# A weight fold with one buffer per pair and 128 moving columns, and weight rounding moved into the first attention

## What was changed

The fold's operands come as one array of 128 x 1984 floats a pair, with the block matrix of W_kr already laid out with its zeros in it. Each of the 8 pairs has a buffer of its own, in FAB, P, MID and WOW, so no load waits for PE. The a2 and N products stream 128 columns (both heads' columns) where they streamed 64, and the copies take the quarters that are wanted. The key transposes come in four groups of four batches, in the last turns. The order of the steps in a turn changes. The feed-forward weights are loaded into WOW after the fold; ACT sums them after the second and third turn of attention (b = 1 and b = 2) and rounds them after b = 4 and b = 5; DVE's four passes come after b = 12 to 15. The weights of five of the eight expert rooms are loaded once the rounding is done and the rows of attention are stored; the other three at the end of the fold. The diff without the lines that name and lay out things:

```diff
@@ -30,6 +30,7 @@
 NW = 8
 WOWN = NW - 3
 WROW = 2 * 2 * 2 * FE + 2 * D
+FOLD = 2 * D + 2 * DC + 2 * D + 512 + CQ + 128
 XW = D + E
 YR = B * S + CAP
 
...
@@ -93,10 +94,7 @@
         xn = sb("xn", [128, 2, D])
         xnT = sb("xnT", [128, 2, 2, 128])
 
-        FAB = sb("FAB", [128, (NW - WOWN) * WROW])
-        FA = FAB[:, 0:2 * 1152].rearrange("p (u n) -> p u n", u=2)
-        FB = FAB[:, 2 * 1152:2 * (1152 + 768)].rearrange("p (u n) -> p u n", u=2)
-        KB = sb("KB", [128, 2, 128])
+        FAB = sb("FAB", [128, 2 * FOLD])
         A1 = sb("A1", [KC, 2, 2, 128])
         A2 = sb("A2", [128, 2, 2, 64])
 
...
@@ -141,8 +139,13 @@
         XGT = sb("XGT", [128, 2, 2, 128])
         WOW = sb("WOW", [128, WOWN * WROW])
 
-        rooms = [WOW[:, r * WROW:(r + 1) * WROW] for r in range(WOWN)]
-        rooms += [FAB[:, r * WROW:(r + 1) * WROW] for r in range(NW - WOWN)]
+        FW = [FAB[:, p * FOLD:(p + 1) * FOLD] for p in range(2)]
+        FW += [wide[:, p * FOLD:(p + 1) * FOLD] for p in range(2)]
+        FW += [MID[:, 3072:3072 + FOLD]]
+        FW += [WOW[:, p * FOLD:(p + 1) * FOLD] for p in range(3)]
+
+        rooms = [FAB[:, r * WROW:(r + 1) * WROW] for r in range(NW - WOWN)]
+        rooms += [WOW[:, r * WROW:(r + 1) * WROW] for r in range(WOWN)]
         WGU = [room[:, 0:2 * 2 * 2 * FE].rearrange("p (e c n) -> p e c n", e=2, c=2) for room in rooms]
         WD = [room[0:FE, 2 * 2 * 2 * FE:WROW].rearrange("p (e d) -> p e d", e=2) for room in rooms]
         TH = sb("TH", [128, 2, FE])
...
@@ -180,16 +183,16 @@
         nm = sb("nm", [128, H1])
         M3 = sb("M3", [128, G1, 3, KV], bf16)
         PE1 = P[:, :, :, :].rearrange("p u h l -> p (u h l)").rearrange("p (k n) -> p k n", k=KV)
-        OT = FA[:, :, :].rearrange("p u n -> p (u n)")[:, 0:1024].rearrange("p (h n) -> p h n", h=2)
+        OT = FAB[:, 0:1024].rearrange("p (h n) -> p h n", h=2)
         RD = sb("RD", [128, 2, G1, 4])
         OA = sb("OA", [128, D])
 
 
-        W1F = wide[:, 0:4 * F1]
-        W2F = PT[:, :, :].rearrange("p q n -> p (q n)")[:, 0:FT * D]
+        W1F = WOW[:, 0:4 * F1]
+        W2F = WOW[:, 4 * F1:4 * F1 + FT * D]
         W1 = sb("W1", [128, 2, 2, F1], bf16)
         W2 = sb("W2", [128, FT, D], bf16)
-        scratch = qT[:, :, :, :].rearrange("p u h s -> p (u h s)")
+        scratch = WOW[:, 4 * F1 + FT * D:]
         ones = sb("ones", [128, 128])
         magic = sb("magic", [128, 2])
         wsum = sb("wsum", [128, 3, 2])
...
@@ -287,11 +290,22 @@
 
         @block.sync
         def _(sp):
+            def fold_in(p):
+                sp.dma_start(FW[p], fold[p]).then_inc(ld_f[p], 16)
+
+            fold_in(0)
             sp.dma_start(CO[:, :], consts).then_inc(ld_const, 16)
+            fold_in(1)
             sp.dma_start(CT[:, :, :], ctx.rearrange("b s c -> s b c")).then_inc(ld_ctx, 16)
-            for p in range(2):
-                sp.dma_start(FA[:, p, :], fold_a[p]).then_inc(ld_fa[p], 16)
-                sp.dma_start(FB[:, p, :], fold_b[p]).then_inc(ld_fb[p], 16)
+            for p in range(2, NP0 - 2):
+                fold_in(p)
+            sp.dma_start(X[:, 0:4, :], x[0:4].rearrange("b s d -> s b d")).then_inc(ld_x, 16)
+            for p in range(NP0 - 2, NP0):
+                fold_in(p)
+            sp.dma_start(GT[:, :, :], gate_t).then_inc(ld_gate, 16)
+            sp.wait_ge(none_ready, 1)
+            sp.dma_start(slots.rearrange("(s n) o -> s (n o)", s=128), none[:, :]).then_inc(cleared, 16)
+            sp.dma_start(X[:, 4:B, :], x[4:B].rearrange("b s d -> s b d")).then_inc(ld_x2, 16)
 
             sp.wait_ge(w2_cleared, 1)
             sp.dma_start(W1F, w1.rearrange("p c n -> p (c n)")).then_inc(ld_w12, 16)
@@ -299,26 +313,13 @@
                 rows = min(128, F1 - t * 128)
                 sp.dma_start(W2F[0:rows, t * D:t * D + D], w2[t * 128:t * 128 + rows, :]).then_inc(ld_w12, 16)
 
-            sp.wait_ge(none_ready, 1)
-            sp.dma_start(slots.rearrange("(s n) o -> s (n o)", s=128), none[:, :]).then_inc(cleared, 16)
-            with sp.Fori(0, NP0 // 2 - 1) as i:
-                for u in range(2):
-
-                    sp.wait_ge(fold_a2, i * 2 + u + 1)
-                    sp.dma_start(FB[:, u, :], fold_b[i * 2 + u + 2]).then_inc(ld_fb[u], 16)
-                    sp.wait_ge(fold_n, i * 2 + u + 1)
-                    sp.dma_start(FA[:, u, :], fold_a[i * 2 + u + 2]).then_inc(ld_fa[u], 16)
-
-            sp.dma_start(X[:, 0:4, :], x[0:4].rearrange("b s d -> s b d")).then_inc(ld_x, 16)
-            sp.dma_start(X[:, 4:B, :], x[4:B].rearrange("b s d -> s b d")).then_inc(ld_x2, 16)
-            sp.dma_start(GT[:, :, :], gate_t).then_inc(ld_gate, 16)
-
-            for r in range(NW):
-                if r == WOWN:
-                    sp.wait_ge(fold_n, NP0)
-                    sp.wait_ge(fold_block, NP0)
+            def weights_in(r):
                 sp.dma_start(WGU[r], wgu[r]).then_inc(ld_w[r], 16)
                 sp.dma_start(WD[r], wd[r]).then_inc(ld_w[r], 16)
+
+            sp.wait_ge(fold_n, NP0)
+            for r in range(NW - WOWN):
+                weights_in(r)
 
             sp.wait_ge(zero_ready, 1)
             for q, first in ((0, B * S), (1, 0)):
...
@@ -332,6 +333,10 @@
                                  X[:, bass.ds(i * 2 + u, 1), :].rearrange("p o d -> p (o d)")).then_inc(sum_begun, 16)
                     sp.wait_ge(row_ready, i * 2 + u + 1)
                     sp.dma_start(routed[bass.ds((i * 2 + u) * S, S), :], XR[:, u, :]).then_inc(row_stored[u], 16)
+
+            sp.wait_ge(w_ready, 1)
+            for r in range(NW - WOWN, NW):
+                weights_in(r)
 
             for b in range(B):
                 sp.wait_ge(kt_staged[b % 2], b // 2 + 1)
...
@@ -387,35 +392,30 @@
 
             def fold_a1_of(p, u):
 
-                pe.wait_ge(fold_block, p + 1)
-                if p == 6:
-
-                    pe.wait_ge(wscale_ready, 1)
+                pe.wait_ge(ld_f[p], 16)
                 for c in range(2):
                     last = mm(bank[u][0:KC, c * 128:c * 128 + 128],
-                              FB[:, u, 512 + c * KC:512 + c * KC + KC], KB[:, u, :], start=True, stop=True)
+                              FW[p][:, 1664 + c * KC:1664 + c * KC + KC], FW[p][:, 1856:1984], start=True, stop=True)
                 last.then_inc(fold_a1, 1)
 
             def fold_a2_of(p, u):
 
                 pe.wait_ge(fold_a1_out, p + 1)
 
-                since(pe, kka_ready, p - 1)
+                since(pe, fold_a2_out, p - 1)
                 for h in range(2):
                     for c in range(2):
-                        last = mm(bank[2 + u][:, h * 64:h * 64 + 64],
-                                  FB[0:KC, u, (c * 2 + h) * 128:(c * 2 + h) * 128 + 128],
-                                  A1[:, u, c, h * 64:h * 64 + 64], start=(c == 0), stop=(c == 1))
+                        at = 1152 + (c * 2 + h) * 128
+                        last = mm(bank[2 + u][:, h * 128:h * 128 + 128], FW[p][0:KC, at:at + 128],
+                                  A1[:, u, c, :], start=(c == 0), stop=(c == 1))
                 last.then_inc(fold_a2, 1)
 
             def fold_v_of(p, u):
-
-                pe.wait_ge(ld_fa[u], p * 8 + (16 - 8 * u))
 
                 since(pe, fold_v_out, p - 1)
                 for h in range(2):
-                    last = mm(bank[6 + u][64 * h:64 * h + 64, 0:D], FA[:, u, 512 + h * 64:512 + h * 64 + 64],
-                              FA[:, u, 640 + h * 256:640 + h * 256 + 256], start=True, stop=True)
+                    last = mm(bank[6 + u][64 * h:64 * h + 64, 0:D], FW[p][:, 512 + h * 64:512 + h * 64 + 64],
+                              FW[p][:, 640 + h * 256:640 + h * 256 + 256], start=True, stop=True)
                 last.then_inc(fold_v, 1)
 
             def fold_n_of(p, u):
@@ -425,43 +425,39 @@
                 since(pe, fold_n_out, p - 1)
                 for c in range(2):
                     for h in range(2):
-                        last = mm(bank[4 + u][:, c * 128 + h * 64:c * 128 + h * 64 + 64],
-                                  FA[:, u, h * 256 + c * 128:h * 256 + c * 128 + 128], A2[:, u, h, :],
-                                  start=True, stop=True)
+                        last = mm(bank[4 + u][:, (c * 2 + h) * 128:(c * 2 + h) * 128 + 128],
+                                  FW[p][:, h * 256 + c * 128:h * 256 + c * 128 + 128],
+                                  A2[:, u, :, :].rearrange("p h d -> p (h d)"), start=True, stop=True)
                 last.then_inc(fold_n, 1)
 
-            def keys_of(p, u):
-
-                for k in range(2):
+            def keys_of(k, u):
+
+                pe.wait_ge(fold_a1_out, min(NP0, k + NP0 - 2))
+                for n in range(4):
                     for par in range(2):
-                        last = mm(bank[2 + u][64 * par:64 * par + 64, 256 + k * 128:384 + k * 128],
-                                  KR[:, 2 * p + k, :], identf, start=True, stop=True)
```

(239 more changed lines are left out.)

## What the kernel has to compute

```python
x = x + xattn0(layernorm(x), ctx, Wq, w_kc_q, w_kc_kv, W_qr, W_kr, Wo)
x = x + moe(layernorm(x), gate_w, wg, wu, wd)
x = x + xattn1(layernorm(x), ctx, ctx)
x = x + ffn(layernorm(x), w_gate, w_up, w_down)

# xattn0
q_hk = (hidden_q @ Wq.T).reshape(b, s, H, K)              # H 16, K 128
q_big = einsum('bshk,hkq->bshq', q_hk, w_kc_q)            # q 192
q_r = einsum('bshq,hqr->bhsr', q_big, W_qr)               # r 64
k_r = einsum('bld,hdr->bhlr', kv_rope, W_kr)              # d 64
attn = softmax(einsum('bhsr,bhlr->bhsl', q_r, k_r))
ctx_c = einsum('bhsl,bld->bhsd', attn, kv_rope)
out = einsum('bhsd,hkd->bshk', ctx_c, w_kc_kv).reshape(b, s, H * K) @ Wo.T
# weights of ffn
scale = 1.0 / clip(mean(abs(w)), 1e-5, None)
w = clip(round(w * scale), -1.0, 1.0) / scale
```

## The kernel as it stood

| | before |
|---|---|
| median of three runs | 753.48 us |
| the profiled execution | 754.88 us, span 752.9 us |
| PE, DVE, ACT, POOL busy | 77%, 63%, 54%, 51% |
| mean granted TensorE clock | 0.907 of full speed |
| fold (first matmul to last key transposes) | 11.0 to 63.1 us |
| first transposes of attention | start at 66.19 us |
| one turn of attention | 15.2 us |
| ACT sum of 128 x 832 absolute weights (L1360) | 0.90 us, and 0.19 to read the sum |
| ACT rounding of 128 x 832 (L1368) | 1.07 us |
| DVE rounding (L1060 to L1063) | 1.89, 1.18, 1.89, 1.09 us, from 65.96 to 71.9 us |
| last row of the routed table stored | issued at 345.38 us |
| last scatter of slots | 361.99 us |

### Profiler output for the unedited kernel

One profiled execution on the slowest core, in us unless ns is written; L12 is line 12 of the kernel. 1 busy time (PEld: TensorE's weight loads), 2 busy tenths in 40 slices (PEclk: granted clock), 3 DMA queues, 4 the chain that ended last, 5 costly groups with the idle time before them and its releaser, 6 DMA issues.

```text
span 752.9 us, 14509 instructions
## 1 busy us (share of the span) xinstructions
PE 583.5 (77%) x4162; PEld 409.1 (54%) x4162; DVE 476.3 (63%) x1366; ACT 406.0 (54%) x1096; POOL 382.9 (51%) x494
## 2 busy tenths in 40 slices
PE   4997599999999999785376787237778777878886
PEld 3886477778777777455143343124344443434554
DVE  4215447777887777545142333358888888868996
ACT  1432656666567666425122222116778777867886
POOL 6001002666676666657477777575544553224441
PEclk9999789999999999886577768758999999999999
DMA  9569900000000000002489998642222200000001
GB/s 303 157 200 288 363 9 17 18 17 25 23 16 17 25 23 16 17 25 91 130 215 251 258 246 195 114 143 78 76 79 69 73 23 21 1 1 16 28 29 42
DMA packets 52217, 70.33 MB, mean 93 GB/s; under 512 B 10768, under 2 KB 38736, under 8 KB 52048
## 3 DMA queue, kind: packets, MB, share of 16 engines
q1 hardware_dynamic: 41936, 60.31, 25.4%
q0 software_dynamic: 10240, 9.52, 7.4%
HBM read 49.01 MB, written 20.79 MB: 93 GB/s over the span
## 4 chain that ended last, share of the span: by engine, by line
issue 30%; PE 22%; POOL 19%; DVE 15%; DMA 10%; ACT 2%; DVEq 1%; POOLq 1%; SPq 1%; ACTq 0%
POOL slots L1618 13%; DMA summed<-OS,SI 5%; DVE nm L1137 4%; DMA XG<-routed,GI 3%; PE PS L483 2%; PE PS L707 2%; PE PS L406 2%; PE PS L740 2%; PE PS L428 2%; POOL summed L1678 2%; PE PS L725 2%; PE PS L633 1%; PE PS L437 1%; ACT P L1392 1%; PE PS L395 1%
## 5 line engine op out<-in xcount | busy, mean ns | idle before, releaser
L1618 POOL DMA_INDIRECT slots<-tok,where x128 | 136.2, 1064 | 38.7 <-issue 38.7
L1392 ACT ACTIVATE P<-PS,nmx 128x128 f32<-128x128 f32 x256 | 91.1, 381 | 17.4 <-DVE nmx L960 17.4
L1137 DVE TENSOR_REDUCE nm<-PS 128x8 f32<-128x1024 f32 x64 | 77.6, 1217 | 3.8 <-PE PS L707 3.3
L1503 ACT ACTIVATE P<-PS 128x512 f32<-128x512 f32 x128 | 72.6, 598 | 11.5 <-PE PS L725 9.1
L483 PE MATMUL PS<-xnT,NV 128*128 128x128 f32 x512 | 66.4, 293 | 8.2 <-ACT xnT L1376 8.2
L483 PEld LDWEIGHTS PS<-xnT,NV 128*128 128x128 f32 x512 | 65.3, 209 | 10.1 <-ACT xnT L1376 9.0
L534 PE MATMUL PS<-NV,MID 128*128 128x256 f32 x256 | 61.5, 385 | 0.0
L1678 POOL DMA_INDIRECT summed<-OS,SI x32 | 50.7, 1586 | 20.1 <-issue 11.5
L725 PE MATMUL PS<-WOW 120*128 120x512 bf16 x128 | 47.5, 393 | 14.0 <-ACT P L1503 10.9
L1604 POOL TENSOR_TENSOR rstd<-veps,negroot 128x1 f32<-128x1 f32 x48 | 29.5, 614 | 55.8 <-DVE veps L935 36.4
L1392 ACT ACTIVATION_READ_ACCUMULATOR P<-PS,nmx 128x1 f32 x256 | 56.2, 220 | 0.0
(11 more groups left out here) (202 smaller groups left out, 1386.8 us busy)
## 6 DMA issues: line engine op xcount, KB each, us to landing
NV<-summed SPq DMA_DIRECT2D x32, 256.0 KB, 3.1
WOW<-wgu SPq DMA_DIRECT2D x20, 384.0 KB, 4.4
FAB<-fold_a SPq DMA_DIRECT2D x8, 576.0 KB, 3.9
FAB<-wgu SPq DMA_DIRECT2D x12, 384.0 KB, 4.4
summed<-YS SPq DMA_DIRECT2D x1, 4224.0 KB, 29.4
WOW<-wd SPq DMA_DIRECT2D x20, 192.0 KB, 5.2
FAB<-fold_b SPq DMA_DIRECT2D x8, 384.0 KB, 3.5
WOW<-turned SPq DMA_DIRECT2D x16, 192.0 KB, 2.4
```

What stands on the lines that cost most here:

```text
L1137: nc.vector.tensor_reduce(nm[:, j * 8:j * 8 + 8], PS[:, j % 2 * 2:j % 2 * 2 + 2, :].rearrange("p a (k t) -> p (a k) t", t=128), AX.X, ALU. ...
L1392: ins = nc.scalar.activation(P[:, u, h, :], bank[h // 4][:, (h % 4) * 128:(h % 4) * 128 + 128], ACT.Exp, bias=nmx[:, u, h:h + 1], accum_ou ...
L1503: nc.scalar.activation(PE1[:, kv, :], bank[4 + kv % 2], ACT.Exp, scale=SCALE1).then_inc(e_ready, 1)
L1618: nc.gpsimd.indirect_dma_start(slots, bass.IndirectOffsetOnAxis(ap=where[:, u, k:k + 1], axis=0), tok[:, u, :], None, bounds_check=E * CAP ...
```

## Expected

PE was taken to bound the fold before, and each pair's load the fold after, if the clock rose. Gains of 24 us (22 fold, 2 first turn) less 12 given back made 753.5 - 24 + 12 = 741.5; predicted 741 us, range 732 to 758.

## Timing with the edit

Run time went down by 3.0%.

The kernel after takes 730.48 us (median of four runs, 728.57 to 731.86), the kernel before 753.2 us beside it (median of four, 751.39 to 754.89). The ratio is 0.9699, 95% interval 0.9674 to 0.9723: 3.0% faster, 22.7 us. The profiled executions are 729.23 and 754.88 us, 25.7 apart, so the two traces together show some 3 us more than the medians. One run further on, 751.98 us with the new kernel at 64 columns, lay over 1.5% above the fastest of its kernel and counts as a slow one, so that medians here are of fast runs alone.

A forecast was written before the change was run, and what follows sets the result against it.

The forecast's parts named there:

- the price of ACT's moved passes: Attention turns: six sums and six roundings of about 1.07 us each move there; about half hidden, costing 7 us.
- the fold, which was to be bound by its loads: Fold: PE about 3.2 us a pair, loads 3.1 at 328 GB/s; first transposes near 44 us, 22 us gained.
- The prediction's reading that the kernel before ran its matmuls at 1.2 GHz throughout the fold: Kernel before: every matmul up to about 71 us runs at 1.2 GHz, though the granted clock reads 1.00.
- Its strongest rival: Fold: clock stays at 1.2 GHz, gaining 4 us only and paying the same 12, about 761 us; slower given 0.13.
- The first attention turn: First turn of attention: no longer meets 6 us of rounding on DVE nor the low clock; 2 us gained.
- What DVE gives back: DVE's four moved passes (1.9, 1.2, 1.9, 1.1 us) cost about 2 us.
- The late expert weights: After 345 us: five rooms, 2.9 MB, load beside the key stores and ahead of the slot list, costing 3 us.

## Looking back

### Why the direction was right and the size was not

The prediction was 741 us with a range of 732 to 758; the kernel takes 730.48, a gain of 22.7 us where 12 were forecast. It named the right cause, a higher TensorE rate in the fold, and sized both sides of the sum wrongly, both in the same direction. The two steps that failed by most are the price of ACT's moved passes (7 us put down, 2.9 measured) and the fold, which was to be bound by its loads (22 us gained) and was bound by PE (25.7). The lines below take the terms one by one.

**The main cause is the rate at which TensorE runs the fold, together with a structure that doesn't make it wait.** In the kernel before, a record of the products a2 and N cost 0.22 us from start to start with 64 streaming columns (the prediction's 0.25 and 0.23 are lengths of entries, with their tails), and a pair took 6.31 us, or 5.40 without its key transposes. After the change a record costs 0.12 us with 128 columns, and a pair without keys takes 3.00 us. That the rate rose early with the columns, and not with unbroken work, was shown from both sides. With these two products alone put back to 64 columns in the kernel after, PE was busy 5.00 of every 5 us from 10 us on, yet stayed at the half rate to about 39.6 us; a turn took 5.46 us and the kernel 740.1 us. With 128 columns alone in the kernel before, the rate doubled at about 17.7 us and the kernel took 739.99 us. So by the medians the columns are worth 9.6 us on top of the rest, and 13.5 alone.

The rest (new buffers, order, no block copies) is worth 13.4 us alone and 9.5 on top of the columns, but its parts weren't measured apart, and the clock has a share in it too. With 64 columns its turn was no shorter than before (5.46 against 5.40 us), and PE had waited for no load in the middle of the fold before. Its first transposes still came 14.6 us earlier, since the first matmul started 5.3 us earlier (the earlier load is some 3 of it, the missing block copies on DVE some 2) and since the rate rose at 39.6 us, behind the first group of sixteen key records. By the slow lengths of the same steps that rise is worth some 9 us, an estimate from this trace; which part of the new order brought it was not tried. At the full rate the buffers do count: with 128 columns in the old ones a pair took 3.65 to 4.6 us, where the new kernel takes 3.00 without keys and 4.2 with sixteen records of them.

The prediction's reading that the kernel before ran its matmuls at 1.2 GHz throughout the fold, although the record says 1.00 there, is thereby borne out. Its strongest rival, a clock that stays low through the fold, was to gain 4 us there and end at 761; the kernel after with 64 columns, slow to 39.6 us of a fold that ended at 50.9, came out at 740.1. With the 9 us just estimated on top, a fold that stays slow to its end would make some 749.

The Trainium skill, "TensorE: Matmul & The Clock Gate", section "What's actually happening", says that the throttled state is the default and activity releases it. The trace agrees as to the slow start: the four records of the product a1 took 1.17 us at 5.8 and 9.0 us and 0.60 at 14.3 us. That section of the Trainium skill also names the state after sustained work as the fast one. By that, the kernel before should have left the half rate early in its fold, in which PE was recorded busy without a break from 11.0 to 59.7 us; it did not, and the measurement decides.

**The bound of the fold after.** The prediction had the loads bound it, 3.1 us a pair at 328 GB/s, with the first transposes at 44 us. The loads ran at 400 to 418 GB/s, PE waited for none after the second, and its own 3.00 us a pair set the pace. The transposes came at 40.45 us: 25.7 us of lead where 22 were forecast. This term was 3.7 us too small. The 328 GB/s were read from 10 to 20 us of the kernel before, at a DMA share of 0.91 and with the feed-forward weights among the loads; the new loads had a share of 1.00 to 1.05.

**The first attention turn.** The rounding that no longer stands there and the higher clock were put at 2 us. The lead grew by 1.9 to the first scores (3.81 us for the first queries against 5.54), but 0.9 of it was gone again by batch 0's sum, since the next two groups of queries fell back to the half rate and took a little longer than before (6.64 and 6.61 us against 6.01 and 6.28). So 1.0 stayed. Here the columns were not enough: with 128 columns alone in the kernel before, PE stood 3.08 us waiting for DVE before the first transposes, and the first queries took 5.47 us, where the new structure paused 0.76 us.

**What ACT gives back.** The prediction let ACT's twelve passes cost 7 us of their 12.8. With them left out the first six turns took 2.9 us less: more than three quarters were hidden, not half. This is the term that was off by most, 4.1 us. Its error is in how much of the passes ACT's waits could take. By blocks, the turns with them were longer by 0.3 us (15.72 against 15.44, the first three sums), 1.1 (16.62 against 15.55), 0.7 and 0.8. In the first of these turns ACT, without the sums, waits 1.20 and 1.14 us for the queries before two copies; with the sums both waits are gone, and the copies end 0.5 us later. So the sums ran in time in which ACT would have waited for PE.

**What DVE gives back.** 2 us were forecast, 0.7 measured in the trace with the four passes left out. The medians, 2.2 us apart, can't tell the two.

**The late expert weights.** 3 us were forecast for five rooms loaded beside the key stores. From the last sum of attention to the slot list the kernel before took 29.9 us and the kernel after 30.7: 0.8 us. The other traces show that this stretch varies: 31.6 to 31.9 us in the three other runs of the new structure, 29.5 in the kernel before with 128 columns, so that 2 us may be nearer. No run left the loads out, so that they cause the difference is not shown. The DMA engines had room there, being busy 3.1 of 10 us from 345 to 355 us before the change and 7.7 of 10 in the next 10.

**A gain that nobody forecast.** The last turn of attention took 13.56 us before and 10.49 after. Before, the granted clock was 0.50 to 0.74 from 314 to 322 us and again 0.61 and 0.53 from 326 to 334; after, it was 0.54 and 0.61 from 290 to 298 and 1.00 from 298 to 312. The kernel before with 128 columns also took 13.56, all three others with the new structure 10.49 or 10.50. So it belongs to the structure and not to the columns, nor to ACT's or DVE's passes; which part of it moved the low stretch away is not settled.

Sum by the traces: 25.7 us of lead at the first transposes and 1.0 more at batch 0, less 2.9 (ACT), 0.7 (DVE) and 0.9 unexplained to batch 14, plus 3.1 in the last turn, less 0.8 to the slot list: 24.5 (the two traces have 24.4 there, and 25.5 at the end of the span). The medians give 22.7; the profiled run of before lies 1.7 us above its median and that of after 1.2 below, which is the difference.

### What to carry to other kernels

Read TensorE's rate from the durations of known shapes, not from the granted clock alone. Eight records of the same product of 64 columns took 0.22 us each early in one trace and 0.12 later in it: the first were at half rate, in a stretch where the engine was busy all the time. Such a chain of small products was made faster here by streaming twice the columns and throwing half of the result away: at the half rate a record took 0.23 us instead of 0.22, and the rate then rose some 26 us earlier. Work moved into the idle time of an engine off the critical path can cost much less than its length: here it cost less than a quarter of it, since the engine had had waits of 1.1 and 1.2 us where the first block of it now runs.

### What the runs showed of the hardware

- PE recorded busy without a break did not by itself end the half rate: it lasted from 11.0 to 59.7 us in the kernel before and from 9.0 to about 39.6 us in the new one with 64 columns. With 128 columns in the same products the rate rose at about 13.8 us in the new kernel, where the first of them had started at 9.99 us, and at about 17.7 us in the kernel before with that change alone, where it had started at 13.03.
- The granted clock reads 1.00 in every window up to 77 us before the change and up to 50 us after it. The durations contradict it: 1.17 us and 0.60 us for the same four records of a1, both under 1.00.
- In both kernels the first turns of attention fell back to half rate (granted clock 0.50 at 80 to 84 us before, 0.64 at 50 to 55 us after). The 32 records of the queries took 6.01 us there before (start at 79.97), and 6.61 after (start at 66.02), instead of 3.73 later on. PE had stood 3.88 and 3.84 us ahead of them. So the earlier rise did not last over the waits of the first turns.
